# Attention stage: the last weighing of a sequence moves behind step 1 of the next, and other work moves to later steps

**Trace summary.** The page is one execution under the profiler, slowest core; times in us unless marked ns, Lnnn a source line. Parts: engine busy times, 40 slices in busy tenths (PEclk is TensorE's granted clock), DMA queues, the critical chain, the costliest instruction groups (busy, mean ns, idle before and its releaser), DMA issues. The chain is left out here.

```text
span 2614.7 us, 50653 instructions
## 1 busy us (share of the span) xinstructions
PE 2112.2 (81%) x15620; PEld 1559.3 (60%) x15620; DVE 1906.7 (73%) x5089; ACT 1430.8 (55%) x2918; POOL 1284.8 (49%) x1209
## 2 busy tenths in 40 slices
PE   6668887887888876689979999298997899799990
PEld 5634444444444445567767887177776777678870
DVE  6676666666666666689867777288887898677775
ACT  4305555555555555577756666255453777566660
POOL 2242322322422424538874667377775388746661
PEclk8758999999999998889999999599999899999995
DMA  2021121121121124401135675110101011357657
GB/s 70 18 85 63 63 75 63 62 75 62 62 78 59 65 79 135 157 10 39 46 135 191 237 239 195 57 30 24 31 9 37 9 39 46 131 197 241 233 194 193
DMA packets 146722, 250.55 MB, mean 96 GB/s; under 512 B 20306, under 2 KB 100228, under 8 KB 136031
## 3 DMA queue, kind: packets, MB, share of 16 engines
q1 hardware_dynamic: 128350, 213.90, 24.7%
q0 software_dynamic: 18176, 34.14, 3.9%
HBM read 165.20 MB, written 85.63 MB: 96 GB/s over the span
## 5 line engine op out<-in xcount | busy, mean ns | idle before, releaser
L1043 DVE TENSOR_REDUCE attn_rowmax<-psum 128x1 f32<-128x512 f32 (+3 forms) x748 | 448.6, 635 | 237.7 <-PE psum L848 236.5
L791 ACT ACTIVATE attn_probs<-psum 128x512 f32<-128x512 f32 (+1 forms) x704 | 374.2, 562 | 389.0 <-PE psum L848 381.6
L839 PE MATMUL psum<-attn_qs,attn_ks 51*128 51x512 bf16 (+3 forms) x1024 | 256.1, 316 | 73.4 <-ACT attn_probs L791 68.1
L839 PE MATMUL psum<-attn_ks,attn_qs 48*128 48x512 bf16 (+3 forms) x1088 | 276.1, 324 | 7.5 <-DVE attn_rowmax L1043 5.6
L1361 POOL DMA_INDIRECT experts_answers<-ffn1a_y_rows,ffn1a_out_row x156 | 164.2, 1053 | 113.4 <-ACT ffn1a_y_rows L1431 73.5
L1361 POOL DMA_INDIRECT experts_answers<-ffn1b_y_rows,ffn1b_out_row x156 | 157.0, 1006 | 119.5 <-ACT ffn1b_y_rows L1431 81.7
L848 PE MATMUL psum<-attn_mask_qk 64*128 64x64 bf16 (+2 forms) x1496 | 195.4, 213 | 0.0
L839 PEld LDWEIGHTS psum<-attn_qs,attn_ks 51*128 51x128 bf16 x1024 | 82.5, 98 | 169.4 <-ACT attn_probs L791 101.2
L1729 DVE TENSOR_TENSOR ffn1a_hl<-ffn1a_h,ffn1a_hh 128x1024 fp32r<-128x1024 f32 x142 | 174.0, 1225 | 11.0 <-issue 0.4
L1729 DVE TENSOR_TENSOR ffn1b_hl<-ffn1b_h,ffn1b_hh 128x1024 fp32r<-128x1024 f32 x142 | 174.0, 1225 | 10.9 <-issue 0.4
L848 PE MATMUL psum<-attn_mask_kq 64*128 64x64 bf16 (+2 forms) x1408 | 181.2, 209 | 0.0
(11 more groups left out here) (424 smaller groups left out, 6292.4 us busy)
## 6 DMA issues: line engine op xcount, KB each, us to landing
ffn1a_w_ring<-experts_packed SPq DMA_DIRECT2D x39, 1026.5 KB, 5.1
ffn1b_w_ring<-experts_packed SPq DMA_DIRECT2D x39, 1026.5 KB, 5.1
attn_qs<-attn_spread SPq DMA_DIRECT2D x72, 192.0 KB
attn_ks<-attn_spread SPq DMA_DIRECT2D x72, 192.0 KB
ffn1a_x_in<-experts_slots SPq DMA_DIRECT2D x39, 264.0 KB, 4.9
ffn1b_x_in<-experts_slots SPq DMA_DIRECT2D x39, 264.0 KB
gla_answers<-experts_answers SPq DMA_DIRECT2D x32, 256.0 KB, 3.0
ffn1b_h<-experts_answers SPq DMA_DIRECT2D x16, 512.0 KB, 5.5
```

Of the source, the lines that this page charges most:

```text
L791: act.activation(probs[:, j % RING, 0:n], ps_exp[j % 2][:, 0:n], ACT.Exp, scale=SCALE).then_inc(exp_ready, 1)
L839: last = pe.matmul(out[:, a * n:(a + 1) * n], stationary[k][r * ROWS:r * ROWS + rows, at, tile_of(w)], moving[k][r * ROWS:r * ROWS + rows, ...
L1043: dve.tensor_reduce(rowmax[:, NT - 1 - w, h:h + len(heads)], score_bank(n, j)[:, 0:len(heads) * width_of(w)].rearrange("p (a c) -> p a c", ...
```

**Starting point.**

| | us |
|---|---|
| median of 3 runs (2618.39 to 2627.38) | 2626.99 |
| the profiled execution's own time | 2616.45 |
| its span | 2614.7 |
| TensorE busy, of the 250 us from 250 to 500 us | 202.24 |
| VectorE busy, same 250 us | 173.91 |
| ScalarE busy, same 250 us | 136.38 |
| GpSimd busy, same 250 us | 74.58 |

**Reference program.**

```python
x = x + attn(layernorm(x))      # x: (16, 512, 128)
# attn: 16 heads of 8 channels
Q, K, V = split(x @ W_qkv.T)    # then rotary embedding of Q and K
scores = Q @ K.T / sqrt(8)      # causal mask
out = softmax(scores) @ V
return out @ W_o.T
```

**Patch.** The weighing of heads 12 to 15 of sequence s is issued after step 1 of sequence s + 1 and no longer after step 43 of s; for the last sequence it stays at the end. It takes the values of its own sequence (`v_aug[s % 2]`). The copy of its result on ScalarE moves from step 0 to step 2, the copy of the next values from step 2 to step 6, and most turns, projections and reads move by one or two steps, as the constants show. On VectorE the last normalising still comes one step ahead of the read of the maxima.

```diff
-    E_MAXIMA, E_LAST_O, E_TOKENS, E_OUT, E_TURN, E_Q, E_K, E_V, E_HALF = 4, 3, 6, 8, 10, 12, 16, 20, 29
-    A_TOKENS, A_TURN, A_V = 7, 11, 22
-    V_MAXIMA, V_LAST_O, V_NORM, V_OUT, V_Q, V_K, V_HALF_READ = 5, 4, 6, 9, 13, 17, 31
+    E_WEIGH, E_LAST_O, E_MAXIMA, E_TOKENS, E_OUT, E_TURN, E_Q, E_K, E_V, E_HALF = 1, 5, 5, 8, 10, 11, 13, 17, 22, 29
+    A_LAST_O, A_VALUES, A_TOKENS, A_TURN, A_V = 2, 6, 9, 12, 24
+    V_LAST_O, V_MAXIMA, V_NORM, V_OUT, V_Q, V_K, V_HALF_READ = 6, 7, 8, 11, 14, 18, 31
...
-                        if j == 0:
+                        if j == A_LAST_O:
                             end_of(s)
-                        if j == 2:
+                        if j == A_VALUES:
                             values(1 - k)
...
-                def weigh(g):
+                def weigh(s, g):
...
-                            last = pe.matmul(ps_o[32 * hh:32 * hh + 32, kt * P:N], v_aug[k][:, kt, 4 * g + hh, :],
+                            last = pe.matmul(ps_o[32 * hh:32 * hh + 32, kt * P:N], v_aug[s % 2][:, kt, 4 * g + hh, :],
...
-                weigh_at = {f * RING + G_END[of] + 2: 2 * f + of for f in range(2) for of in range(2)}
+                weigh_at = {f * RING + G_END[of] + 2: 2 * f + of for f in range(2) for of in range(2) if 2 * f + of < GROUPS - 1}
...
+                    if j == E_WEIGH and s > 0:
+                        weigh(s - 1, GROUPS - 1)
                     if j in weigh_at:
-                        weigh(weigh_at[j])
+                        weigh(s, weigh_at[j])
...
-                weigh(GROUPS - 1)
+            weigh(NB - 1, GROUPS - 1)
...
+                        if j == V_LAST_O:
+                            normalise(o_heads, channels_of(3), s * 4 + 2)
                         if j == V_MAXIMA:
                             read_maxima(1, s)
-                        if j == V_LAST_O:
-                            normalise(o_heads, channels_of(3), s * 4 + 2)
```

**Effect.** The kernel now needs 1.1% more time.

The change made the kernel slower: 2650.27 us (2644.4 to 2656.93, 4 runs) against 2624.2 us of the kernel before, a ratio of 1.0106 with a 95% interval of 1.0075 to 1.0137. The forecast was 2603 us.

What follows compares the result with a forecast made beforehand. TensorE's queue and what it waits for were taken to bound the attention stage; gains of 13, 11 and up to 13 us made 37, of which 24 were kept: 2627 - 24 = 2603 us, 8 times in 10 between 2582 and 2620.

Steps and rivals of the forecast that it cites:

- The removed wait: TensorE's wait for the last exponential before the last weighing, 0.83 us a sequence: hidden under two steps of matmuls, about 13 us gained.
- The wait at the tokens: TensorE's 22.1 us at the turn of the tokens: half, 11 us, gained as VectorE's moments fall beside the weighing.
- The wait before the value projection: TensorE's wait for the rotation: the value projection stands one step further from it, up to 13 us gained.
- The balance: Of 37 us gained, part comes back as waits for exponentials; about two thirds, 24 us, kept.
- The strongest way to the slower side: Query and value projections nearer the weighings of steps 14 and 24: no gain stays, 19 us added, 2646 us; slower: 0.07.

**Why the prediction was wrong.**

**The main cause.** The change made two operands of TensorE late, and TensorE stood for them in nearly every sequence: 22.2 us in 15 waits at step 29 for the maxima that GpSimd splits, and 18.9 us in 14 waits at step 0 for the transfer of the next keys and queries. With both operands brought earlier and all else of the change kept, the kernel took 2577 us beside 2617 us of the kernel before (ratio 0.9849), where the change as made has a ratio of 1.0106. One edit alone left 2627 us (sine half of the query rotation earlier) or 2618 us (stacks issued earlier).

**The removed wait: right.** The prediction had the wait for the last exponential vanish, 13 us. It fell from 13.4 to 0.8 us.

**The wait at the tokens: right way, too large, and not for the reason given.** It was to fall by half, 11 us; it fell by 7.1 us, from 22.1 to 15.0 us. The reason given was that VectorE's moments fall beside the moved weighing. But with the weighing put back and the later places kept, the wait was 10.9 us, and 12.4 us with the sine half earlier too; so the fall comes with the later places and does not need the moved weighing.

**The wait before the value projection: wrong.** Up to 13 us were to be gained because that projection moved away from the rotation that it waits for. But the projection moved from step 20 to 22, and the turn at step 21, now ahead of it, waits for the same rotation, through the bank they share: 15.4 us there, where the projection had 13.9 us. A wait is not removed by moving one of two users.

**The balance: this step failed.** The prediction took waits for exponentials as the only thing that could grow, and let a third of the gain go back to them. They grew by 3.5 us, from 67.6 to 71.1 us. What grew was a wait for GpSimd, 22.2 us, and one for a transfer, 18.9 us. Neither was looked at, since they showed as 0.2 us and as none before:

- GpSimd's chain from the rotated queries to the split maxima had no slack: the matmul that needs them started 0.14 to 0.15 us after its end in the kernel before, just as in the changed kernel, where it waits for it. Moving the query's rotation from steps 13 and 14 to 14 and 15 put its sine half behind a row maximum that the weighing of step 14 holds up; the starts of its two halves drew apart from 1.20 to 2.67 us, 1.47 us more, and the wait is 1.49 us. A move of one step cost much more than a step's place suggests, because a 2.36 us block lies between those two steps.
- The last weighing, with its wait, was 3.1 us in which the stacks could still arrive: 9.9 us lay between their issue and step 0. Without it step 0 wanted them after 7.5 us, and got them after 8.8 us. The weighing that the change moved away, and the idle time that it removed, had been covering a transfer.

**The strongest way to the slower side: right in size by chance, wrong in mechanism.** 2646 us were named for it, 2650 us were measured, but its reason was ScalarE with one exponential fewer under each heavy block, because the query and value projections stand nearer to the weighings at steps 14 and 24 (by one step, it said; the value projection moved by two). The waits for exponentials hardly grew, and with the two late operands gone the same blocks in the same places ran 1.5% faster than the kernel before. Nor was the moved weighing at fault by itself, though it uncovered the transfer: put back ahead of step 0, with the later places kept, it gave 2682 us, and 2631 us once the sine half was earlier too.

**What the waits cost beyond themselves.** Taking both away shortened the stage by 72.2 us though they were 41.1 us long. The granted clock was 0.92 to 0.94 with them and 0.99 to 1.00 without, and 23 of the 29 waits were followed by a stretch at 0.50, half of full speed. Over the 680 us from 250 to 930 us the clock averages 0.935 with the waits and 0.994 without; at half speed that is 13% of the time against 1%, some 80 us, which is an estimate of up to 40 us of lost work at full speed, and 72.2 - 41.1 = 31 us is what was seen. The Trainium skill, "TensorE: Matmul & The Clock Gate", section "HAM oscillation — how this bites in real kernels", describes such a pattern with longer waits: waits of some 3 to 5 us for data between bursts of matmuls send TensorE to the low clock, and each next burst starts there. This trace agrees in kind, with 0.50 from 589 us on after the wait that ends at 587.66 us; but the waits here last at most 2.0 us, and not every one was followed by the low clock.

**Where the gain over the kernel before may come from.** The kernel before has its own low clock, 0.93 to 0.95 in the same windows, though it has neither of the two waits. There each of 15 waits for the turn of the tokens, 1.47 us long, is followed by a stretch at 0.50 within 3 us (a second wait, of 0.73 us for the copy of the tokens on ScalarE, stands close behind it in each sequence):

```profile
547.52 0.63 PE L894 MATMUL psum<-ident,attn_o_tok 128*128 128x128 f32 x4 [1.47 <-DVE attn_mT L1050]
```

The granted clock is the third number from the end of these windows of 1 us:

```profile
549.00:550.00 1.00, 0.45 (x3) 0.46 (x3) 0.93 (x2) 0.98 (x3) 0.00 (x0) 0.86 0.04 12
550.00:551.00 1.00, 1.00 (x6) 1.00 (x6) 0.00 (x0) 0.00 (x0) 0.00 (x0) 0.50 0.00 0
```

The change made this wait 1.00 us, and a stretch at 0.50 followed it in 1 of 15 sequences, and in 3 of 15 once the two late operands were earlier as well. So the shorter wait at the tokens, which the prediction priced by its length alone, may have given more through the clock; no run changes it alone. With both operands earlier the stage lasts 720.0 us where the kernel before has 761.4, 41.4 us less, but TensorE's waits in it sum to 133 us against 140. The clock averages 0.994 against 0.943, which is an estimate of up to 35 us.

**What stays open.** With the weighing put back and the later places kept, the clock was lower still (0.85 to 0.89) though TensorE's waits in the stage sum to less than those of the change, 156 us against 173, and its wait at the tokens is as short, at most 1.0 us. Its long stretches at 0.50 begin soon after the weighing ahead of step 0, behind waits of at most 0.58 us each. No run here tells why.

**What to carry to other kernels.**

In a program of fixed places, a wait of zero is not slack: before moving a producer, read for each consumer the distance from the end of the producer's chain to the start of the consumer, on every engine and transfer that the moved work feeds, and compare it with the distance that stands there when the consumer does wait. Here GpSimd's chain had 0.14 to 0.15 us in both cases, so no slack; the transfer had 9.9 us, and in the changed kernel it took 8.8, so by estimate 1.1 us of slack, less than the 2.4 us by which step 0 came nearer. Before removing an idle stretch, ask what arrives during it. And when a place moves by one step, look at what stands between the two steps: a heavy block there counts whole.

**What was not expected of the hardware.**

Two waits of 1.3 to 1.5 us on average, in a sequence of 50 us, cost TensorE more than their own length: with both taken away the stage shrank by 72.2 us for 41.1 us of waits, and its granted clock was then 0.99 to 1.00, where it had been 0.92 to 0.94. With one of the two left it stayed at 0.95 to 0.97. So the gains of the two edits did not add: 0.73% and 1.01% alone, 2.57% together. The kernel before is no exception: at 0.93 to 0.95 without either wait, it has one of 1.47 us elsewhere in each sequence.
